# Attention and FFN layer on 8 cores: one TensorE signal for each group of matmuls, and a later first weight load

## What was changed

TensorE instructions no longer all add to `te`: only the last of each group that another engine waits for does. In the FFN's main loop nothing signals but the matmuls that free a quarter of the weights, since the LoRA matmuls behind it signal. The wait of the first weight quarter on the last attention matmul (`o_last_t`) is dropped, and all four quarters now stand behind the wait for the end of the attention stage.

```diff
                 tv = p.op("tensor", "transpose",
                           psT[:, bank * 1024 + i * 128: bank * 1024 + (i + 1) * 128],
-                          dump_bf[:, kc * 128:(kc + 1) * 128], idn[:, :], sem=te)
+                          dump_bf[:, kc * 128:(kc + 1) * 128], idn[:, :],
+                          sem=te if i == 7 else None)
...
-                                      start=(kc == 0), stop=(kc == NKC - 1), sem=te)
+                                      start=(kc == 0), stop=(kc == NKC - 1),
+                                      sem=te if kc == NKC - 1 else None)
...
                               K_fm[:, h * TFULL + n * 512: h * TFULL + (n + 1) * 512],
-                              start=True, stop=True, sem=te)
+                              start=True, stop=True, sem=te if n == 3 else None)
...
-                              start=(blk == 0), stop=(blk == 15), sem=te)
+                              start=(blk == 0), stop=(blk == 15),
+                              sem=te if blk == 15 else None)
...
             b_ptrans_and_o(*pend)
-            o_last_t = te.n
             emit_wo(NQT - 1)
...
             def emit_ker_quarter(hf, q):
                 if hf == 0 and q == 0:
-                    p.wait("gpsimd", te, o_last_t)
-                if hf == 0 and q == 1:
                     p.wait("gpsimd", te, b_done_t)
                     p.wait("gpsimd", ss, b_done_s)
                     p.wait("gpsimd", sv, b_done_v)
...
                             for cb in range(4):
+                                keep = hf == 0 and idx == 7 and kc % 8 == 7 and cb == 3
                                 mm = p.op("tensor", "matmul", psA[:, cb * 512:(cb + 1) * 512],
...
-                                          start=(kc == 0), stop=False, sem=te)
+                                          start=(kc == 0), stop=False,
+                                          sem=te if keep else None)
```

More of the change, by code:

```diff
@@ L419, in build_nc @@
                                       lhs, W64[:, kc * KV + n0 * 512: kc * KV + (n0 + 1) * 512],
-                                      start=(kc == 0), stop=(kc == NKC - 1), sem=te)
+                                      start=(kc == 0), stop=(kc == NKC - 1),
+                                      sem=te if kc == NKC - 1 and n0 == 1 else None)
                     vmm_done[s] = mm
@@ L601, in b_ptrans_and_o @@
                                   psT[:, bank * 1024 + i * 128: bank * 1024 + (i + 1) * 128],
-                                  pbuf[:, blk * 128:(blk + 1) * 128], idn[:, :], sem=te)
+                                  pbuf[:, blk * 128:(blk + 1) * 128], idn[:, :],
+                                  sem=te if i == 7 else None)
                     p.wait("vector", te, tv)
@@ L645, in emit_wo @@
                                   W64[:, kc * D + cb * 512: kc * D + (cb + 1) * 512],
-                                  start=(kc == 0), stop=(kc == NH - 1), sem=te)
+                                  start=(kc == 0), stop=(kc == NH - 1),
+                                  sem=te if kc == NH - 1 else None)
                     p.wait("vector", te, mm)
@@ L686, in emit_ln2_trans @@
                                   src[:, (kc % 16) * 128:(kc % 16 + 1) * 128],
-                                  idn[:, :], sem=te)
+                                  idn[:, :], sem=te if i == 7 else None)
                     p.wait("vector", te, tv)
@@ L840, in build_nc @@
                                       B_catT[:, hf * 2048 + cb * 512: hf * 2048 + (cb + 1) * 512],
-                                      start=False, stop=True, sem=te)
+                                      start=False, stop=True, sem=te if cb == 3 else None)
                         kermm_done = mm
```

## The computation

```python
n = layernorm(x)
q, k, v = n @ wq, n @ wk, n @ wv         # 32 query heads, 8 key/value heads, head 128
s = softmax(einsum("bghqd,bhdk->bhqk", q, k) / sqrt(128))   # the 4 query heads of a group are summed
x = x + einsum("bhqk,bhkd->bhqd", s, v) @ wo                # 1024 x 4096
n = layernorm(x)
x = x + n @ kernel + bias + lora(n)      # kernel 4096 x 4096; LoRA of rank 32, one per sequence half and a shared one
```

## The kernel as it stood

| | |
|---|---|
| time, median of 2 runs | 2824.79 us (2756.07 to 2893.51) |
| time of the profiled execution | 2751.06 us |
| its span, slowest core (core 7) | 2749.5 us |
| spans of the 8 cores | 2728.4 to 2749.5 us |
| TensorE busy | 1606.3 us (58%), 8320 matmuls |
| VectorE busy | 708.1 us (26%) |
| ScalarE busy | 404.6 us (15%) |
| granted TensorE clock, mean of the core | 0.747 of full speed |
| HBM traffic | 140 GB/s over the span |

### Profiler output for the unedited kernel

The page is one execution under the profiler, slowest core; times in us unless marked ns, Lnnn a source line. Parts: engine busy times, 40 slices in busy tenths (PEclk is TensorE's granted clock), DMA queues, the critical chain, the costliest instruction groups (busy, mean ns, idle before and its releaser), DMA issues.

```text
span 2749.5 us, 20753 instructions; the slowest of 8 cores (2728.4 to 2749.5 us)
## 1 busy us (share of the span) xinstructions
PE 1606.3 (58%) x8320; PEld 807.7 (29%) x8320; DVE 708.1 (26%) x979; ACT 404.6 (15%) x347; POOL 54.3 (2%) x90
## 2 busy tenths in 40 slices
PE   1181818180999287566456556554028868548687
PEld 0131313130444033333333333332003323213233
DVE  3224252610000230344443444443001101001011
ACT  1001020200000000443443443442000000000000
POOL 0000000000000010000000000000000000000000
PEclk7595959595999698566666567666559979769798
DMA  9949394949210762600101201014981131971311
GB/s 200 194 114 211 100 220 117 208 109 211 91 62 0 207 101 97 122 31 38 54 31 62 92 31 62 31 42 115 182 166 46 47 110 47 186 137 55 123 55 53
DMA packets 113886, 286.08 MB, mean 104 GB/s; under 512 B 7680, under 2 KB 69120, under 8 KB 98112
## 3 DMA queue, kind: packets, MB, share of 16 engines
q0 software_dynamic: 31200, 101.72, 22.9%
q1 hardware_dynamic: 80000, 148.95, 15.8%
q10 hardware_dynamic: 2592, 34.08, 4.0%
HBM read 318.28 MB, written 67.63 MB: 140 GB/s over the span
## 4 chain that ended last, share of the span: by engine, by line
PE 50%; DMA 14%; DVE 11%; ACT 10%; another core or an unknown queue 10%; issue 3%; SPq 2%; DVEq 0%; ACTq 0%; POOLq 0%
PE psA L67 39%; ACT P_tm L67 8%; DMA s_wqe<-wqecP 6%; DVE stats L67 5%; PE psO L67 4%; PE psT L67 4%; DMA xnbuf<-s_xn 3%; PE psW L67 3%; DVE xnb L67 3%; SPq L52 2%; DVE PT_sb L67 2%; DMA xbuf<-x_own 2%; DMA ker_bf<-ker 1%; DVE ptmpb L67 1%
## 5 line engine op out<-in xcount | busy, mean ns | idle before, releaser
L67 PE MATMUL psA<-ker_bf,xnbuf 128*128 128x512 bf16 x2048 | 488.7, 404 | 297.8 <-DMA xnbuf<-s_xn 170.7
L67 PE MATMUL psA<-xnbuf,W 128*128 128x512 bf16 x1536 | 342.3, 387 | 84.8 <-DMA xnbuf<-s_xn 80.6
L67 PEld LDWEIGHTS psA<-ker_bf,xnbuf 128*128 128x128 bf16 x2048 | 209.2, 103 | 577.1 <-issue 364.8
L67 PE MATMUL psT<-idn,xn_tm 128*128 128x128 bf16 x512 | 59.2, 307 | 318.7 <-ACT xn_tm L67 200.5
L67 PEld LDWEIGHTS psA<-xnbuf,W 128*128 128x128 bf16 x1536 | 152.1, 99 | 274.1 <-issue 99.9
L67 DVE TENSOR_TENSOR xnb<-xnb,psA 128x512 f32<-128x512 f32 x64 | 39.7, 681 | 744.2 <-PE psA L67 744.2
L67 PE MATMUL psA<-K_fm,Q_fm 128*128 128x512 bf16 x256 | 116.1, 606 | 171.3 <-ACT P_tm L67 170.4
L67 DVE TENSOR_REDUCE stats<-psA 128x1 f32<-128x2048 f32 x64 | 145.9, 2279 | 65.0 <-PE psA L67 65.0
L67 PE MATMUL psO<-PT_sb,V_tm 128*128 128x128 bf16 x1024 | 98.3, 272 | 103.6 <-DVE PT_sb L67 103.6
L67 PE MATMUL psA<-W,xnbuf 128*128 128x512 bf16 x512 | 113.8, 386 | 73.4 <-DMA xnbuf<-s_xn 73.4
L67 PEld LDWEIGHTS psT<-idn,xn_tm 128*128 128x128 bf16 x512 | 51.3, 142 | 327.0 <-issue 326.7
(11 more groups left out here) (60 smaller groups left out, 997.0 us busy)
## 6 DMA issues: line engine op xcount, KB each, us to landing
wqb<-wq POOLq DMA_DIRECT2D x32, 1024.0 KB, 14.3
ker_bf<-ker POOLq DMA_DIRECT2D x8, 4096.0 KB, 63.6
xnbuf<-s_xn SPq DMA_DIRECT2D x7, 4096.0 KB, 18.0
s_xn<-xnbuf SPq DMA_DIRECT2D x6, 4096.0 KB, 23.3
xbuf<-x_own ACTq DMA_DIRECT2D x8, 2048.0 KB, 14.2
xbuf<-x_oth ACTq DMA_DIRECT2D x8, 2048.0 KB, 12.3
xnb<-s_xnew SPq DMA_DIRECT2D x16, 1024.0 KB, 5.0
out<-xnb SPq DMA_DIRECT2D x16, 1024.0 KB, 4.4
```

Of the source, the lines that this page charges most:

```text
L67: ins = getattr(e, name)(*args, **kw)
```

## Measured

The kernel needs nearly the same time, 0.45% more.

| | before | changed |
|---|---|---|
| median, same chip | 2755.19 us (10 runs) | 2766.93 us (11 runs) |
| ratio | | 1.0045, 95% interval 1.0032 to 1.0059 |
| profiled execution | 2751.06 us | 2770.26 us |
| its span, slowest core | 2749.5 us (core 7) | 2768.6 us (core 3) |

The changed kernel is slower by 0.45%, about 12 us.

The account below looks back on a forecast made before the run. It took TensorE to be bound by its granted clock and the results and transfers it waits for. Profiled 2751 + 0 (signals) - 9 (output store) + 10 (saturated stretch) = 2752 us; it predicted 2753 us, range 2730 to 2785.

Parts of the forecast that it names:

- Signals, 0 us: TensorE's signals everywhere: sparser ones change nothing, as every wait still ends at the same last matmul; 0 us.
- Weights no longer delay the last output's store, 9 us back: End of attention: the last output's store meets no weight load, so ScalarE waits up to 11.4 us less; 9 counted.
- The saturated stretch, 10 of the 28 us: From 1923.7 us to the first FFN matmul: 4 MB more weights, 28 us if all delays TensorE; 10 counted.
- The prediction's strongest way to the other side: First FFN matmul: all 28 us delay it, in every core at once, without the 9 back; about 2779 us.
- a net of 1 us: Whole kernel: signals 0, output store -9 and saturated stretch +10 take the profiled 2751 us to 2752 us.

## Review

### Why the prediction was wrong

At the end of the attention the kernel stores the second normalized tile of 512 tokens and loads the first one into the same buffer; the FFN's first matmul waits for this load, which shares the DMA engines with the weights. Ratios are times over that of the kernel before.

The main cause: the first quarter of the FFN weights, issued late, lengthens the stream of weights that the load has to share the DMA engines with. The load, from its issue to the first FFN matmul, grows by 19.6 us (47.0 to 66.6, median of 8 cores), against 7.3 us won at the last attention output's store. That is the 12 us measured (2766.93 against 2755.19 us). With all signals dense and the quarter late the kernel was slower (ratio 1.0074, interval 1.0045 to 1.0104); with sparse signals and the quarter early it was not (1.0007, 0.999 to 1.0025).

- **Signals, 0 us: right.** Four matmuls of 512 columns and sixteen transposes of 128 take 1.87 us before and after, and with sparse signals and the early quarter the ratio was 1.0007.
- **Weights no longer delay the last output's store, 9 us back: right, a little large.** It was 7.3 us.
- **The saturated stretch, 10 of the 28 us: the step that failed.** The late quarter adds about 28 us of weights to the stretch in which the engines are saturated, and the prediction let 10 of them delay TensorE. Its reason was that the store and load "stand in another queue, which shared the engines with the weights", so that "they may not be slowed" and the added work "runs under the first matmuls". Half of it held: the store took 77.8 us before and 78.0 after, since weights are in flight for nearly all of it in both. For the load it failed. A queue of its own does not give it a fixed share of the bytes: while both had work, the engines took packets from the two queues one for one. The changed kernel's DMA view of core 3 shows it, 2026.5 to 2046.5 us, in the middle of the load:

```profile
q0 software_dynamic: 789, 3.22, 89.1%
q1 hardware_dynamic: 789, 0.81, 15.7%
```

789 packets each, but a weight packet has 4 KB (3.22 MB / 789) and one of the tile's 1 KB, so the tile gets a fifth of the bytes, 0.04 MB/us. At that rate its 4.2 MB would take some 100 us; in effect most of the load waits until the weights are through. The last 22 us of it show that (2046.5 to 2068.5 us; q0 now has mostly the small loads behind the weights):

```profile
DMA packets 6916, 5.41 MB, mean 246 GB/s; under 512 B 3688, under 2 KB 6499, under 8 KB 6772
q1 hardware_dynamic: 2959, 3.86, 62.2%
q0 software_dynamic: 3957, 1.55, 59.8%
```

The tile's are the 6499 - 3688 = 2811 packets of 1 KB, 2.9 MB or 0.13 MB/us; the rest of q1 is the read of the residual.

So a quarter more in the weight queue pushes the load's end back by about the quarter's own time. An estimate from these rows: the early quarter took about 28 us; in that time the load moves 28 x 0.04 = 1.1 MB, which at the 0.13 MB/us of the last 22 us are 9 us; 28 - 9 = 19 us, where 19.6 were measured and 10 counted. The prediction's strongest way to the other side had all 28 us, but gave nothing back at the output's store.

The Trainium skill's page "DMA: Bandwidth & Descriptors", in its section "Queues, rings and completion order", says that each engine "round-robins between the queue rows it has work for, at *packet* granularity". The trace agrees, with 789 packets against 789; the page's typical 9 to 17 descriptors in a packet are not something these rows show.

Three interventions bear on the mechanism. With the last of the four late quarters held back until the tile had landed, the load was back at 38.0 to 50.9 us and the time at 1.0001 of before (7 us kept at the output's store, up to 5.8 spent waiting for the held quarter). With the early quarter behind the output stores, 11 us ahead of the rest and not 41 to 45, the delay was in between (ratio 1.0023, 132.3 us from the store's issue to the first matmul against 124.9 and 144.5). There it lay in the store (109 us for 78), with weights in flight from its start, and the load took 22 us, as it came when the weights were nearly through: it is the two together that the weights push back. With the tiles' scratch laid out in runs of 32 KB, packets of some 30 KB took turns with those of 4 KB. The DMA view of the kernel with these runs and the early quarter shows 10 us of its load (core 4, 1949 to 1959 us):

```profile
DMA packets 202, 3.07 MB, mean 307 GB/s; under 512 B 16, under 2 KB 16, under 8 KB 113
q1 hardware_dynamic: 105, 2.67, 79.2%
q0 software_dynamic: 97, 0.40, 28.1%
```

Still about one for one (16 of q1's 105 are under 512 B, the other 89 have 30 KB on the mean), but now q1 has 2.67 of 3.07 MB, and the load takes 24.2 us with the quarter late and 23.8 with it early.

That 2766.93 us lie in the range of 2730 to 2785 is owed to its width. The sum had a net of 1 us where the runs show 12, clear of noise (ratio 1.0045, 1.0032 to 1.0059). A gain of 9 and a loss that the prediction itself placed between 0 and 28 us were netted to no change, and the loss was put at a third of its span without a look at what each queue moved. The DMA views of the kernel before held the answer: from 1963.1 to 1983.1 us both queues moved 692 packets, the weights 2.83 MB, the store 0.71 MB.

A larger gain may lie in the order of the tiles, and no run tried it: the FFN loads the first tile over the second, though the second is complete in the buffer when the attention ends. A kernel that begins with the second would not have its first matmul wait for the store and the load (144.5 us); it would wait for the first weight quarter, and then for the others. The runs with the long runs show what such a start can be worth: there the first matmul came 38.7 us (early quarter) and 58.8 us (late) after the store's issue where it had been 124.9 and 144.5, TensorE then waited 9 to 17 us for each later quarter of the weights, and 1.5% of the time was won.

### What to carry to other kernels

When two transfers run at once, compare packets and bytes of each queue in a short window, not the total rate: a critical transfer in small pieces beside a bulk one in large pieces gets most of its bytes only when the bulk one is through. Then lay it out in long runs, which was worth the most here (ratio 0.9845), or put the bulk load well ahead of it or behind its landing. Ask as well whether the critical transfer is needed at all. Moving a prefetch later is not free because its data are needed late; ask what else uses the engines in the stretch that it moves to. Where TensorE's first wait changes its releaser, the time from an issue to the first matmul is no longer the time of that transfer.

### What the runs showed of the hardware

- Two queues that both had work shared the DMA engines one packet for one packet, for packets of 1 KB against 4 KB (789 and 789), and about so for packets of up to 32 KB against 4 KB (105 and 97). A load of 4.2 MB beside the weights took 24 us in long runs, 47 or 67 us in pieces of 1 KB (medians, early and late quarter), and the kernel before became 1.55% faster by the layout alone (ratio 0.9845, 0.9819 to 0.9871). Some 4 us of that come from two later loads that have the engines to themselves: the waits for them were 24.0 and 22.7 us before, 22.2 and 20.1 with long runs (slowest cores).
- It matters whether the bulk stream is already flowing. Issued 0.5 us ahead of the weights, the store moved 1262 packets of 1 KB in its first 5 us while no weight packet moved, and ended after 78 us; issued 11 us behind the first weights, it moved 191 packets in 10 us against 367 of the weights and took 109 us (medians of 8 cores). What the weights' queue does in those 5 us no run here shows, nor what a store issued just behind the weights would get.
